# A graph kernel's opening in two stages, with layer two's item sort spread over the steps of layer one's edge loop

## The edit

Constants, edge load and the load of the features (with their statistics and layer one's weights) become one stage. A second one locates the items of both layers with one set of one-hot products and gathers the edge tiles of both, beside the projections, whose splits and stores go by five blocks at a time. Layer two's derivation and sort become a generator whose pieces VectorE takes one at a time at the ends of the first 72 steps of layer one's edge loop (VectorE's loop is unrolled that far; it has under 72 pieces); its results are stored at the end of that stage, and turned by TensorE in the node stage behind it.

```diff
--- before.py
+++ after.py
+            net.src_rows = held("src_rows", [P, L1.cols, P], F32)
             with ExitStack() as first:
...
+                def held0(name, shape, dt):
+                    return first.enter_context(nc.sbuf_tensor(name, shape, dt))
+                net.w_qkv0 = held0("w_qkv0", [P, 3 * D], F32)
+                with nc.sbuf_tensor("raw", [P, JT, KW, P], I32) as raw:
+                    run(start, raw)
+                run(sort_edges)
+                net.local0 = held0("local0", [P, L0.cols * P], F32)
+                net.src0 = held0("src0", [P, L0.cols * P], I32)
+                net.blocks0 = held0("blocks0", [1, L0.cols * P], I32)
...
+                q0 = held0("q0", [P, NB * 3 * D], BF16)
                 run(nodes0, q0)
                 run(edges0, q0)
...
+def start(net, raw):
...
+        @block.scalar
+        def _(act):
+            x = a["x"]
+            for c in range(0, NB, CHUNK):
+                act.dma_start(net.x[0:NODES, c:c + CHUNK, :],
+                              x[c * NODES:(c + CHUNK) * NODES, :].rearrange("(b p) d -> p b d", p=NODES))\
+                    .then_inc(x_loaded, 16)
...
+            dve.wait_ge(x_loaded, 16 * 6)
+            for b in range(NB):
+                dve.bn_stats(net.st[:, b, :], net.x[:, b, :])
...
+class Locate:
...
-        pool.memset(self.within[:, :, :], 1.0).then_inc(self.blank, 1)
-        pool.memset(self.code[0][:, :, 0:1], 0.0).then_inc(self.blank, 1)
-        pool.memset(self.w[0][:, :, 0:1], 1.0).then_inc(self.blank, 1)
-        pool.memset(self.chains[:, 0, :, 0:1], 0.0).then_inc(self.blank, 1)
-        pool.memset(self.chains[:, 1, :, 0:1], 1.0).then_inc(self.blank, 1)
-        pool.wait_ge(self.blank, 5)
-        pool.memset(self.within[:, :, 0:1], 0.0).then_inc(self.blank, 1)
-        self.number_items(pool)
-        self.gather_tiles(pool)
+        for j in range(L1.cols):
+            pool.indirect_dma_start(net.own1[:, j, :, :].rearrange("p k e -> p (k e)"), None, net.edges,
+                                    bass.IndirectOffsetOnAxis(ap=self.tile_i[:, 1, j:j + 1], axis=0))\
+                .then_inc(self.own_gathered, 16)
...
         with self.nc.allow_non_contiguous_dma(reason="one word for each tile"):
-            sp.dma_start(self.edge_dst[:, 1, :], self.net.edges.rearrange("(j p) c -> p j c", p=P)[:, :, 0])\
-                .then_inc(self.bounds_loaded, 16)
-        self.turn_blocks(sp, self.net.groups1)
+            sp.dma_start(self.edge_dst[:, 0, :], edges[:, :, P - 1]).then_inc(self.loaded, 16)
+            sp.dma_start(self.edge_dst[:, 1, :], edges[:, :, 0]).then_inc(self.loaded, 16)
...
+        dve.wait_ge(self.loaded, 32)
+        chain(dve.tensor_copy(ends[:, :, :], self.edge_dst[:, :, :]))
+        self.quotient(dve, high[:, 2:4, :], ends[:, :, :], NODES)
+        self.quotient(dve, place[:, 1, :], ends[:, 0, :], GROUP)
+        for k, (lay, quotient) in enumerate(((L0, high[:, 2, :]), (L1, place[:, 1, :]))):
+            chain(dve.scalar_tensor_tensor(out=place[:, k, :], in0=quotient, scalar=float(lay.count - 1),
+                                           in1=net.tiles[:, :], op0=ALU.min, op1=ALU.add))
+        self.quotient(dve, high[:, 0:2, :], place[:, :, :], P)
...
+        for k in range(HEAPS):
+            sets = slice(k * JT, (k + 1) * JT)
+            chain(dve.tensor_tensor(self.at_high[:, sets, :], spread(net.lane[:, 0:NB].unsqueeze(1), [P, JT, NB]),
+                                    spread(high[:, k, :].unsqueeze(2), [P, JT, NB]), ALU.is_equal))
+            dve.tensor_tensor(self.at_low[:, sets, :], spread(net.lane[:, :].unsqueeze(1), [P, JT, P]),
+                              spread(low[:, k, :].unsqueeze(2), [P, JT, P]), ALU.is_equal).then_inc(self.found, 1)
...
+        dve.wait_ge(self.summed, 1)
+        dve.tensor_copy(heap[:, :, :].rearrange(line), ps[:, 0:HEAPS * NB]).then_inc(self.heaped, 1)
+        dve.wait_ge(self.prefixed, 1)
+        chain(dve.tensor_copy(total[:, :, :].rearrange(line), ps[:, 2 * BANK:2 * BANK + HEAPS * NB]))
...
+    def derive(self, dve):
...
+        dve.wait_ge(self.floats_done, 1)
+        chain(dve.tensor_tensor(outs[0][:, :, :], dst, spread(self.base0[:, :].unsqueeze(2), [P, L0.cols, P]),
+                                ALU.add))
+        dve.tensor_copy(self.rows16[:, :, :], outs[0][:, :, :]).then_inc(self.rows_ready, 1)
+        dve.wait_ge(self.floats_done, 2)
...
+class Derive:
...
+        net = self.net
+        sp.wait_ge(self.rows_ready, 1)
+        sp.dma_start(net.flag_rows.rearrange("(j p) c -> p j c", p=P),
+                     self.flags[:, :, :, :].rearrange("p j k e -> p j (k e)")).then_inc(self.stored, 16)
+        sp.wait_ge(self.rows_ready, 2)
+        sp.dma_start(net.key_rows.rearrange("(j p e) -> p j e", p=P, e=P), self.rows16[:, :, :])\
+            .then_inc(self.stored, 16)
+        sp.wait_ge(self.chains_ready, 1)
+        with self.nc.allow_non_contiguous_dma(reason="two flags for each item"):
+            for k in range(2):
+                sp.dma_start(net.chain_rows[k].rearrange("(j p s) -> p j s", p=P, s=2), self.chains[:, k, :, :])\
+                    .then_inc(self.stored, 16)
...
                 dve.tensor_tensor(least, low, high, ALU.min).then_inc(self.v_done, 1)
                 dve.tensor_tensor(most, low, high, ALU.max).then_inc(self.v_done, 1)
                 self.done += 2
+                yield
                 dve.wait_ge(self.v_done, self.done)
...
+        chain(dve.memset(self.within[:, :, :], 1.0))
+        chain(dve.memset(self.within[:, :, 0:1], 0.0))
+        yield
+        chain(dve.memset(self.code[0][:, :, 0:1], 0.0))
+        chain(dve.memset(self.w[0][:, :, 0:1], 1.0))
+        chain(dve.memset(self.chains[:, 0, :, 0:1], 0.0))
+        chain(dve.memset(self.chains[:, 1, :, 0:1], 1.0))
+        yield
...
+        yield
         chain(dve.tensor_tensor_scan(self.rank[:, :, :].rearrange(line), self.within[:, :, :].rearrange(line),
                                      self.code[0][:, :, :].rearrange(line), 0.0, ALU.mult, ALU.add))
+        yield
...
-            layer_norm_stats(dve, net, net.x, stats, aggr, 1)
+            layer_norm_stats(dve, net, net.x, None, aggr, 1, collect=False)
             layer_norm_scale(dve, net, std_ready, scale_ready, 1)
-            programs.derive(dve)
...
+            it.locate(dve)
...
+            def split(c):
+                k = c % 2
+                mine = slice(c * SPLIT, (c + 1) * SPLIT)
+                dve.wait_ge(evacuated, (c + 1) * SPLIT)
+                split3(dve, *(q_parts[:, mine, s, :] for s in range(3)), qkv[:, k * SPLIT:(k + 1) * SPLIT, 0:D],
+                       rest[:, :, :], parts, c * 4)
+            split(0)
+            split(1)
+            split(2)
+            it.derive(dve)
+            split(3)
+            it.take(dve)
+            split(4)
+            it.last_items(dve)
...
+            for b in range(NB + 1):
+                if b == 18:
+                    it.floats(act)
+                evacuate(b)
...
+            for b in range(SPLIT):
+                project(b)
+            it.heaps(pe)
+            for b in range(SPLIT, NB + 1):
+                project(b)
+            it.turn(pe)
...
             over_turns(sp, L0.steps, load)
+            it.store(sp)
...
@@ -1230,8 +1239,12 @@
                     scores(n - 1, (s - 1) % RING, (turn + 1 if s else turn) * (16 * G))
                 if there(n - 2):
                     messages(n - 2, (s - 2) % RING)
-            over_turns(dve, L0.steps, step)
+                if isinstance(n, int):
+                    next(pieces, None)
+            pieces = it.derive(dve)
+            over_turns(dve, L0.steps, step, peeled=PEELED)
+            assert next(pieces, None) is None
...
+            dve.wait_ge(src_turned, 1)
+            dve.tensor_copy(net.src1[:, :], ps[:, 4 * BANK:6 * BANK]).then_inc(src_taken, 1)
...
+            for k in range(2):
+                act.wait_ge(rho_turned, k + 1)
+                act.copy(net.rho[:, k * BANK:(k + 1) * BANK], ps[:, 7 * BANK:8 * BANK]).then_inc(rho_taken, 1)
...
+                for j in range(HALF):
+                    last = pe.transpose(ps[:, 7 * BANK + j * P:7 * BANK + (j + 1) * P],
+                                        net.rho_rows[:, k * HALF + j, :], net.ident[:, :])
+                last.then_inc(rho_turned, 1)
...
+            for j in range(L1.cols):
+                last = pe.transpose(ps[:, 4 * BANK + j * P:4 * BANK + (j + 1) * P], net.src_rows[:, j, :],
+                                    net.ident[:, :])
+            last.then_inc(src_turned, 1)
...
```

More of the change, by code:

```diff
@@ L186, in build @@
         net.part1 = sb("part1", [P, 1], F32)
-        net.ones16 = sb("ones16", [P, 1], BF16)
+        net.eps = sb("eps", [P, 1], F32)
+        net.tiles = sb("tiles", [P, JT], F32)
+        net.number = sb("number", [P, L1.cols], F32)
         net.zeros = sb("zeros", [P, BANK], BF16)
@@ L204, in run, with held @@
```

(208 more changed lines are left out.)

629 lines of the change are left out of this document (336 added, 293 removed).

## The computation

```python
edge_index = jnp.stack([src, dst])
h = jnp.maximum(_layernorm(x, axis=-1), 0.0)
x = x + _L0_gnn_ref(h, src, dst, Wq, Wk, Wv, Wo, ...)
h = jnp.maximum(_layernorm(x, axis=-1), 0.0)
x = x + _L1_gnn_ref(h, edge_index, edge_type_5, W_Q, W_K, W_V, ...)
# layer one
score = jnp.einsum('ehd,ehd->eh', K[src], Q[dst]) / np.sqrt(DH)
score = jnp.exp(jnp.clip(score, -5.0, 5.0))
wV = jax.ops.segment_sum(V[src] * score[:, :, None], dst, num_segments=n)
z = jax.ops.segment_sum(score, dst, num_segments=n)
h_attn = (wV / (z[:, :, None] + 1e-06)).reshape(n, D)
x = _ln(h + (h_attn @ Wo + bo), ln1_g, ln1_b)
return _ln(x + relu(x @ W1 + b1) @ W2 + b2, ln2_g, ln2_b)
# layer two, for each edge type r
logits = (q * k).sum(-1) / scale + attn_bias[r][None, :]
exp_l = jnp.where(mask[:, None], jnp.exp(masked_logits - max_v[dst]), 0.0)
attn = exp_l / (sum_exp[dst] + 1e-12)
out = out + jax.ops.segment_sum(attn[:, :, None] * v, dst, num_segments=n)
```

## The kernel as it stood

| what | value |
|---|---|
| time, median of 3 (range) | 2826.39 us (2824.94 to 2827.01) |
| the profiled execution: its own time, its span | 2835.72 us, 2834.1 us |
| first gather of layer one's edge loop | 252.31 us into the span |
| PE, PEld (weight loads), DVE busy | 73%, 60%, 66% of the span |
| ACT, POOL busy | 18%, 62% of the span |
| mean granted TensorE clock | 0.654 of 2.4 GHz |

### One profiled run, no edit

One profiled execution on the slowest core, in us unless ns is written; L12 is line 12 of the kernel. 1 busy time (PEld: TensorE's weight loads), 2 busy tenths in 40 slices (PEclk: granted clock), 3 DMA queues, 4 the chain that ended last, 5 costly groups with the idle time before them and its releaser, 6 DMA issues. The chain is left out here.

```text
span 2834.1 us, 51313 instructions
## 1 busy us (share of the span) xinstructions
PE 2077.3 (73%) x11838; PEld 1698.3 (60%) x11840; DVE 1880.8 (66%) x4237; ACT 505.4 (18%) x1654; POOL 1745.8 (62%) x1808
## 2 busy tenths in 40 slices
PE   0205999999999999996492677777778777777752
PEld 0103889888888889896351455555555555555532
DVE  2495555555565655555573678888888888888854
ACT  0202000000000000002672112222222222221223
POOL 2203777777777777772004477777777777777723
PEclk9956555555555555555696677778677777776765
DMA  2303444444444444443089566666666666666622
GB/s 82 66 5 111 125 127 126 126 126 124 127 128 129 128 125 126 128 128 60 1 296 311 153 159 157 155 156 158 159 154 161 158 159 155 161 158 157 154 55 53
DMA packets 277501, 377.62 MB, mean 133 GB/s; under 512 B 72063, under 2 KB 215004, under 8 KB 277454
## 3 DMA queue, kind: packets, MB, share of 16 engines
q0 software_dynamic: 84816, 235.59, 31.8%
q1 hardware_dynamic: 192638, 141.46, 18.5%
HBM read 320.84 MB, written 56.04 MB: 133 GB/s over the span
## 5 line engine op out<-in xcount | busy, mean ns | idle before, releaser
L1645 POOL DMA_INDIRECT kv_<-kv,idx_ x912 | 886.3, 972 | 310.7 <-issue 300.1
L1159 POOL DMA_INDIRECT kv<-kv,idx x808 | 799.7, 990 | 383.5 <-issue 226.9
L1260 PE MATMUL psum<-msg,oh 128*128 128x128 f32 x1616 | 615.6, 484 | 43.6 <-DVE oh L1204 20.5
L1977 PE MATMUL psum<-q,oht_ 128*128 x2736 | 359.5, 255 | 259.7 <-DVE prod_ L1824 232.4
L1977 PEld LDWEIGHTS psum<-q,oht_ 128*128 128x128 bf16 x2736 | 262.3, 103 | 382.9 <-issue 323.4
L1260 PEld LDWEIGHTS psum<-msg,oh 128*128 128x128 f32 x1616 | 430.4, 326 | 64.6 <-issue 64.6
L1262 PEld LDWEIGHTS psum<-msg,oh 128*128 128x128 f32 x1616 | 434.2, 328 | 0.0
L1211 DVE TENSOR_TENSOR prod<-kv,psum 128x512 f32<-128x512 f32 x202 | 138.9, 688 | 376.2 <-DMA kv<-kv,idx 376.0
L2008 PE MATMUL psum<-msg_,oh_ 128*48 128x144 f32 x1824 | 352.0, 359 | 13.9 <-issue 9.6
L1262 PE MATMUL psum<-msg,oh 128*128 128x8 f32 x1616 | 346.2, 288 | 0.0
L1250 PE MATMUL psum<-q,oht 128*128 x2424 | 311.2, 297 | 34.8 <-DVE prod L1211 33.1
(11 more groups left out here) (304 smaller groups left out, 2134.6 us busy)
## 6 DMA issues: line engine op xcount, KB each, us to landing
rows_<-key_rows SPq DMA_DIRECT2D x228, 128.0 KB, 3.9
rows<-local_rows SPq DMA_DIRECT2D x202, 128.0 KB, 3.3
table<-out_ SPq DMA_DIRECT2D x228, 78.8 KB
kv<-qkv SPq DMA_DIRECT2D x25, 660.0 KB
kv_<-kv,idx_ POOLq DMA_INDIRECT x912, 3.2
kv<-kv,idx POOLq DMA_INDIRECT x808
q_parts<-q_parts SPq DMA_DIRECT2D x25, 480.0 KB
q<-q_parts SPq DMA_DIRECT2D x25, 480.0 KB, 10.4
```

The lines of the kernel that those rows point to most:

```text
L1159: pool.indirect_dma_start(kv[:, s, i, :], None, net.kv0, bass.IndirectOffsetOnAxis(ap=idx[:, s, i:i + 1], axis=0))\
L1260: pe.matmul(net.psum[:, cols(blocks[i] * D, D)], oh[:, s, i, :], msg[:, s, i, 0:D], start=False, stop=False, skip_group_check=True)
L1645: pool.indirect_dma_start(kv[:, s, i, :], None, net.kv1, bass.IndirectOffsetOnAxis(ap=idx[:, s, i:i + 1], axis=0))\
L1977: last = pe.matmul(ps[:, i * D:(i + 1) * D], oht[:, o, i * P:(i + 1) * P], q1[:, cols(groups[i] * (3 * D) + part * D, D)], start=(part == ...
```

## Measured

Change in run time: -3.9%.

The changed kernel takes 2716.47 us (2715.2 to 2718.62), against 2826.7 us before: 0.9607 of the time, 95% interval 0.9595 to 0.9618, or 110.2 us less. The range given held it near its upper end. The two traces differ by more than the medians, 117.1 us of span, because the profiled execution of before was itself 9.0 us above its median and that of after 2.2 us above; where in the kernel those 7 us lie isn't known.

The account below looks back on a forecast made before the run. Little overlaps in the 252.3 us opening; GpSimd paces layer one's edge loop. 47 + 77 + 12 + 16 = 152, less 12, saves about 140; 2826.4 - 140 + 7 gives 2693, put at 2690 us, range 2664 to 2718.

Parts of the forecast that it names:

- The opening: Before layer one's first edge gather, 252.3 us: about 140 us saved, the first gather near 112 us.
- The 47 and the 16: Opening: one shared location with features loaded beside the edges saves 47 us; overlapping half the splits and copies saves 16.
- The store of short pieces: End of the opening: 11.6 us of waiting before the first gather, thought to be for this store, go away.
- What the opening adds: Opening: an estimated 12 us taken off for fifteen tile gathers, the wait for layer two's and bigger one-hot comparisons.
- The edge loop: Layer one's edge loop: GpSimd sets pace, VectorE's 1.1 us more a step fits 5.2; 0 to 20 us lost, 6 likely.
- the 3 us put on for overlap: Merged stages: a little more overlap moves the forecast from 2693 to 2690 us.
- a loss of 2 us a step: Edge loop: in-order pieces break overlap, 72 steps lose over 2 us each, about 2835 us; chance of slower 0.03.
- the full addition of each piece: Edge loop: each piece only adds its own time, giving 2767 us, still faster than before.

## Review

### Why the prediction was right, and which term was too small

The main cause of the outcome: the opening, up to the first gather of layer one's edge loop, shrinks from 252.3 to 111.3 us, 141.0 us, and 22.9 us of that come back in the edge loop, mostly because VectorE's added pieces make GpSimd's gather instructions longer: a gather that starts while VectorE runs an instruction with two inputs in SBUF, or a fast one with one, is held until that instruction ends. The rest of the kernel grows by 1.0 us.

- **The opening, right.** The forecast was 140 us saved and a first gather near 112 us; it stands at 111.3. The sum held as a whole: 77 us of layer two's sort out of the way, one location of items instead of two with the features loaded beside the edges (47), the store of short pieces gone (12), half of the splits and copies overlapped (16), less 12 for what is added. The 47 and the 16 weren't run apart. With the sort as one block ahead of the loop the kernel took 2764.4 us, so the new opening is worth about 65 us by itself and spreading the sort another 48. The spreading's 48 are less than the sort's 77.4 because GpSimd gathers four steps ahead during the block, so that GpSimd stands for 64.2 us only, and because the pieces slow the loop, by 15.4 us in steps 5 to 55.
- **The store of short pieces, right.** The 11.6 us between VectorE's last copy and the first gather were put down to it. Written as 32 adjacent bytes for each partition instead of 4-byte pieces (an order in which layer two can't use them, with the same work otherwise), the store let the kernel before start its loop 10.0 us earlier and took 10.5 us off it. The change takes it to the end of the loop, where it mostly lies beside the last gathers; a gap of 3.1 us in the gathers stands beside it there, and that the store causes it isn't shown.
- **What the opening adds, right in size.** 12 us were taken off for work that doesn't hide. A part of it has a name now: SyncE waits from 62 to 74 us for block numbers stored in short pieces, before it may store keys and values, and ScalarE's buffers stay full for 20.8 us. With two of those stores issued first the loop began 7.9 us earlier and the kernel took 2708.4 us (0.9575 of before, its interval touching that of the change alone, 0.9607).
- **The edge loop, mis-sized.** This is the term that put the time high in the range. The forecast said that GpSimd sets the pace, with 0.98 us and a gap of 0.3 for each gather, and that 1.1 us more of VectorE a step fits in 5.2; 0 to 20 us would be lost by jitter, 6 likely. The pace was GpSimd's and VectorE's time did fit. What failed is the step from "fits" to "costs little": the 72 steps with pieces took 17.9 us more (374.4 to 392.3), and not through late results. GpSimd waited for nothing new there; its instruction took 1.07 us instead of 0.98. The whole loop lost 22.9 where 6 stood in the sum: 20.0 us in longer gathers and 2.8 in the one gap near its end. The pace was taken as a fixed 0.98 us a gather, though that mean already held some of the effect: in the kernel before, a gather took 0.95 us beside a reduction, and 1.02 to 1.40 when it started within VectorE's comparison or message product.
- **Which property of the pieces does it.** On the kernel with the block ahead of its loop, 56 steps with two sort instructions more (128x512 f32, both inputs in SBUF) cost 14.1 us, 56 with two fast tensor_scalar (128x1024 f32, one input, twice the elements in the same time) 13.8 us, and 56 with two reductions of the same 0.69 us (one input in SBUF) 1.5 us, which its runs don't separate from nothing. VectorE was busy 79.0, 79.2 and 83.8 of 100 us in them, and in each about 1.2 us a step more than without them. So the cost goes with the form of VectorE's instruction and not with its load. The Trainium skill, page "SBUF — State Buffer", section "Who interferes with whom", says that VectorE and GpSimd share one pair of SBUF ports, that VectorE takes it with two SBUF inputs (against a GpSimd instruction that reads SBUF) or in a two-port fast mode, and that on this chip a reduction never contends. The traces agree for all three forms; the gathers read their row numbers from SBUF. The page also infers that a tensor_tensor, which is the form with two inputs, doesn't stall the making of DMA descriptors on GpSimd. Here it held the gather instructions as long as the fast form did; whether they wait with their reading or with their descriptors isn't shown.
- **Why it costs only a quarter of the added time.** Over the eight kernels run, all 965 gathers that started within a VectorE instruction of either form (at least 0.1 us behind its start and 0.2 us before its end) ended 0.81 to 0.85 us after that instruction, and none of 1,115 that started within a reduction or a product with PSUM was stretched. The same section says that the engine that comes second is fully blocked until the first has finished; for these gathers the traces agree. A gather that starts outside such an instruction loses nothing by it, and one that starts late in it loses little: two fast instructions of 0.69 us in a step added 0.33 us a step ((282.9 - 266.3) / 51).
- **The rest of the gap.** 141.0 - 22.9 - 1.0 is 117.1 us, the medians give 110.2. The sum was built on the trace of an execution 9 us above its median, and taken from the median; that and the 3 us put on for overlap at the end of the sum make up what the loop doesn't. Where those executions differ in the kernel stays open.
- **The ways to a slower end.** Neither a loss of 2 us a step nor the full addition of each piece came about: 17.9 us over 72 steps is 0.25 us a step, a quarter of the 1.07 us that a step's piece takes on the mean.

### What to carry to other kernels

Serial work of one engine is well placed in the idle time of a loop that another engine paces, but ask what the paced engine shares with it: where GpSimd issues the gathers, count VectorE's instructions with two SBUF inputs and its fast one-input forms, not its free microseconds. Here about 1.2 us of them a step cost about 0.3 us, a quarter. Look first in the trace at hand, whether the paced instruction is longer when it starts within one of the other engine's: here it already was in the kernel before. And a queue that waits for a store in 4-byte pieces (12 to 13 us here) must have nothing behind it that another engine needs.

### What the runs showed of the hardware that was not expected

- A gather instruction of GpSimd took 1.00 us on the mean in steps 5 to 55 with nothing added, 1.08 with added instructions of two SBUF inputs, 1.08 with fast scalar instructions and 1.01 with reductions, each adding about 1.2 us of VectorE a step.
- A gather that started within a VectorE instruction with two SBUF inputs, or within a fast scalar one, ended 0.82 us (0.81 to 0.85) after that instruction, 965 times of 965. A gather that started within a reduction, or within a product with one input in PSUM, took 0.94 to 0.96 us, 1,115 times of 1,115.
- The gap of 0.30 us between two such instructions stayed the same in all of them.
- Two stores of 1,024 pieces of 4 bytes held up the end of a stage for 13.2 us after their issue; with 128 pieces of 32 bytes each it was at most 4.0 us.
